# A mixture-of-experts block: tile order, row buffers and the final residual of the tile stage rearranged

## The chip, the cores and the metric

The kernel runs on one core of a Trainium2 chip. The metric is the time of one execution on the device in microseconds (us), less is better. Engines are called as in the profile: PE (TensorE), DVE (VectorE), ACT (ScalarE), POOL (GpSimd) and SP (SyncE, which issues most of the DMAs).

## What is computed

A transformer block over 8 batches of 512 tokens with 128 features, all in fp32. An attention part with modulated layer norms comes first; then the part that matters here, a mixture of 8 experts of which each token takes 2, and a gated residual:

```python
xf = xn.reshape(-1, d)                       # normalised tokens
tp, ti = jax.lax.top_k(probs, K)             # K = 2 of E = 8 experts
tp = tp / (jnp.sum(tp, axis=-1, keepdims=True) + EPS_TOPK)
h = jax.nn.gelu(jnp.einsum('td,efd->tef', xf, W1) + b1, approximate=False)
y = jnp.einsum('tef,edf->ted', h, W2) + b2
out = jnp.einsum('ted,te->td', y, w)         # w: the two weights, 0 elsewhere
...
x = x + gb * (h + out)                       # h: the input of the expert part
```

The kernel computes only the two experts that each token takes.

## The kernel before

The code is written by hand for each engine: every engine has one list of steps in a fixed order, and semaphores hold the lists together. There are three stages.

*Attention and routing.* Per batch: norms, attention, scores, the two experts of each token. POOL scatters each token's normalised row, with the row number of its result and its gate, to the list of its expert in HBM (L395). X keeps the residual; DVE adds the gated input of the expert part to it at the end of this stage (`residual`, counted by `s_res`).

*Tiles.* The lists are cut into tiles, 16 big ones of 512 rows and 7 small ones of 256, and ORDER (L47) says which tile stands at which of the 23 positions. For each position s:
- SP loads the tile's rows into one of XRING = 5 buffers of XI (`tile_rows`, L301) and the expert's weights, 1028 KB, into one of WRING = 3 buffers of WB (`tile_weights`, L291). A row buffer is free when the results of the tile that had it are scattered (wait at L304, its queue entry is shown as L305); a weight buffer is free when `results` of the tile that had it is done (s_ye). The loop is rows s, weights s, rows s+1, and so on, and one wait holds up all behind it.
- PE transposes the rows (`transpose_rows`), multiplies them with W1 in four chunks of 128 hidden features (`first_product`, three matmuls each, as values are split into a high and a low part), and the activated chunks with W2 (`second_product`, three matmuls, LAG = 3 chunks behind the first). Then it transposes the result back (`transpose_results`). Transpositions of both kinds run on L763.
- ACT applies gelu twice to each chunk (L602, L603).
- DVE splits the transposed rows (`rows_split`, L1441 and L1443), makes each chunk's low part (`hidden_lo`, L1452), adds the bias to the result (`results`, L1460) and multiplies the transposed result by the gates (`gated_rows`, L1471), into one of YRING = 3 buffers.
- POOL scatters the gated rows to `parts` in HBM, one DMA for each 128 rows (L404): four for a big tile, two for a small one.

PE's loop before the change (L1045 to L1054), and DVE's (L1718 on):

```python
first_product(s, n)
if n == 0 and s + 1 < TILES:
    transpose_rows(s + 1)
if n == 3 and s >= 1:
    transpose_results(s - 1)
if g >= LAG:
    second_product((g - LAG) // CH, (g - LAG) % CH)
```

```python
hidden_lo(s * CH + n)
if n == 0 and s + 1 < TILES:
    rows_split(s + 1)
if n == 1 and s >= 1:
    results(s - 1)
if n == 3 and s >= 1:
    gated_rows(s - 1)
```

*The last pass.* When all results are scattered, SP loads both parts of each batch (512 KB, L333). DVE adds them (L1478), multiplies by the gate row (L1480) and adds that to X (L1483); SP stores X (L336), 256 KB a batch. Before the tile stage 140 small matmuls (`keep_busy`, L748) keep PE occupied.

Of the kernel before, what the change touches and what calls it, by code (L numbers as in the profile page):

```python
# [10 lines left out]
ACT = mybir.ActivationFunctionType  # L11
ALU = mybir.AluOpType
AX = mybir.AxisListType

P = 128
NB = 8
NJ = 4
TOK = P * NJ
# [3 lines left out]
CH = 4  # L22
LAG = 3
# [17 lines left out]
ROW = P + 4  # L41
# [2 lines left out]
BIG, SMALL = 2 * TOKENS // TOK, E - 1  # L44
TILES = BIG + SMALL
HALF = TOK // 2
ORDER = (0, 1, 16, 2, 3, 17, 4, 5, 18, 6, 7, 19, 8, 9, 20, 10, 11, 21, 12, 13, 14, 15, 22)  # L47
WROW = 4 * TOK + 8
XRING = 5
WRING = 3  # L50
YRING = 3

# [3 lines left out]
def adaln_block(nc, x, wqv, wo, bqv, bo, gb, wg, bg, w12, b1, b2, c_t, wmod, mod_dram, w_dram, out):  # L56
    with ExitStack() as ctx:
        def sb(name, shape, dt=F32):
            return ctx.enter_context(nc.sbuf_tensor(name, shape, dt))

        def sem(name):
            return ctx.enter_context(nc.semaphore(name))
# [5 lines left out]
        X = sb("X", [P, NB * TOK])  # L68
# [18 lines left out]
        IDENT = sb("IDENT", [P, P])  # L87
# [40 lines left out]
        TAB = sb("TAB", [P, 2, TILES], I32)  # L128
        PAD = sb("PAD", [P, NJ, ROW])

        WORK = sb("WORK", [P, 6 * TOK])
        WB = sb("WB", [P, WRING, WROW], F32R)
        XH = sb("XH", [P, 2, TOK], F32R)
        XL = sb("XL", [P, 2, TOK], F32R)
# [5 lines left out]

        WRAW = WORK[:, 0:2 * TOK].rearrange("p (i n) -> p i n", i=2)
        WSP = WORK[:, 2 * TOK:6 * TOK].bitcast(F32R).rearrange("p (i h n) -> p i h n", i=2, h=2)

# [15 lines left out]
        def raw_w1(e):  # L159
# [3 lines left out]
        HF = HT  # L163
        XI = WORK[:, 0:XRING * NJ * ROW].rearrange("p (i n) -> p i n", i=XRING)
        YT = XN[:, 0:2, :]
        YS = V[:, 0:YRING, :].rearrange("p i (q d) -> p i q d", q=NJ)
        PARTS = ARENA[:].rearrange("p (i k n) -> p i k n", i=NB, k=2)

        bank = [ctx.enter_context(nc.psum_tensor(f"bank{k}", [P, 512], F32)) for k in range(8)]
# [38 lines left out]
        ld_wt = [sem(f"ld_wt{k}") for k in range(WRING)]  # L208
        ld_xi = [sem(f"ld_xi{k}") for k in range(XRING)]
        sc_y = [sem(f"sc_y{k}") for k in range(YRING)]  # L210
        ld_pt = [sem(f"ld_pt{k}") for k in range(NB)]
        s_xt, s_xh, s_xl, s_pre, s_gelu, s_hl, s_used, s_ye, s_yt, s_ys, s_o0, s_o1, s_res2, st_out = (
            sem(n) for n in ("s_xt", "s_xh", "s_xl", "s_pre", "s_gelu", "s_hl", "s_used", "s_ye", "s_yt", "s_ys",
                             "s_o0", "s_o1", "s_res2", "st_out"))

        block = ctx.enter_context(nc.Block())

# [5 lines left out]
        def tok(t, j):  # L223
            return t[:, j * P:(j + 1) * P]

        def per_token(t):
            return t.rearrange("p (j d) -> p j d", j=NJ)

        def list_tile(row, nq=NJ):
            return lists[ds(row, P * nq), :].rearrange("(p q) d -> p (q d)", q=nq)  # L230

        def blocks(s):


            return NJ if ORDER[s] < BIG else NJ // 2

        def width(s):
            return blocks(s) * P

        def scattered_rows(s):  # L240


            return sum(16 * blocks(k) for k in range(s % YRING, s + 1, YRING))

        def xs(b):
            return slice(b * TOK, (b + 1) * TOK)
# [3 lines left out]
        def _(sp):  # L250
# [42 lines left out]
            def tile_weights(s):  # L293

                if s >= WRING:
                    sp.wait_ge(s_ye, s - WRING + 1)
                e = sp.value_load(TAB[0:1, 1, ORDER[s]:ORDER[s] + 1], min_val=0, max_val=E - 1)
                sp.dma_start(WB[:, s % WRING, :].bitcast(F32),
                             w_split[ds(e, 1), :, :].rearrange("o p c -> p (o c)")).then_inc(ld_wt[s % WRING], 16)

            def tile_rows(s):  # L301

                if s >= XRING:
                    sp.wait_ge(sc_y[(s - XRING) % YRING], scattered_rows(s - XRING))  # L304
                row = sp.value_load(TAB[0:1, 0, ORDER[s]:ORDER[s] + 1], min_val=0, max_val=NULL)  # L305
                sp.dma_start(XI[:, s % XRING, 0:blocks(s) * ROW], list_tile(row, blocks(s))
                             ).then_inc(ld_xi[s % XRING], 16)

# [177 lines left out]
        def _(act):  # L486
# [104 lines left out]
            def gelus(s):  # L591
                for n in range(CH):
                    g = s * CH + n
                    slot = g % RING
                    if n == 0:
                        act.wait_ge(ld_wt[s % WRING], 16 * (s // WRING + 1))
                    act.wait_ge(s_pre, g + 1)
                    if g >= RING:
                        act.wait_ge(s_used, g - RING + 1)
                    bias = WB[:, s % WRING, 4 * TOK + n:4 * TOK + n + 1].bitcast(F32)  # L600
                    n_rows = width(s)
                    nc.scalar.activation(HF[:, slot, 0:n_rows], bank[slot][:, 0:n_rows], ACT.Gelu, bias=bias)  # L602
                    nc.scalar.activation(HH[:, slot, 0:n_rows], bank[slot][:, 0:n_rows], ACT.Gelu, bias=bias  # L603
                                         ).then_inc(s_gelu, 1)
# [131 lines left out]
            for s in range(TILES):  # L736
                gelus(s)


        @block.tensor  # L740
        def _(pe):
            mm = nc.tensor.matmul
# [11 lines left out]
            for k, col in ((0, 1), (1, 0)):  # L754
                last = mm(bank[0][:, k * NB:(k + 1) * NB], WMOD[:, col * P:(col + 1) * P], SIL[:, 3, :],
                          start=True, stop=True)
# [4 lines left out]
            def transposes(dst, src, count=NJ):  # L761
                for j in range(count):
                    last = nc.tensor.transpose(tok(dst, j), src(j), IDENT[:])  # L763
                return last
# [144 lines left out]
            def transpose_rows(s):  # L909

                pe.wait_ge(ld_xi[s % XRING], 16 * (s // XRING + 1))
                if s > 0:
                    pe.wait_ge(s_xl, s)
                transposes(bank[6], lambda q: XI[:, s % XRING, q * ROW:q * ROW + P], blocks(s)).then_inc(s_xt, 1)
# [16 lines left out]
            def second_product(s, n):  # L931

                g = s * CH + n
                y, hh, hl = (t[:, 0:width(s)] for t in (bank[4 + s % 2], HH[:, g % RING, :], HL[:, g % RING, :]))
                if n == 0 and s >= 2:
                    pe.wait_ge(s_ye, s - 1)
                hi = WB[:, s % WRING, TOK + n * P:TOK + (n + 1) * P]
                lo = WB[:, s % WRING, 3 * TOK + n * P:3 * TOK + (n + 1) * P]
                pe.wait_ge(s_gelu, g + 1)
                mm(y, hi, hh, start=(n == 0), stop=False)  # L940
                mm(y, lo, hh, start=False, stop=False)  # L941
                pe.wait_ge(s_hl, g + 1)
                mm(y, hi, hl, start=False, stop=(n == CH - 1)).then_inc(s_used, 1)  # L943

            def transpose_results(s):

                pe.wait_ge(s_ye, s + 1)
                if s > 0:
                    pe.wait_ge(s_ys, s)
                transposes(bank[7], lambda q: tok(YT[:, s % 2, :], q), blocks(s)).then_inc(s_yt, 1)  # L950
# [94 lines left out]
            for s in range(TILES):  # L1045
                for n in range(CH):
                    g = s * CH + n
                    first_product(s, n)
                    if n == 0 and s + 1 < TILES:
                        transpose_rows(s + 1)  # L1050
                    if n == 3 and s >= 1:
                        transpose_results(s - 1)
                    if g >= LAG:
                        second_product((g - LAG) // CH, (g - LAG) % CH)  # L1054
            for g in range(TILES * CH - LAG, TILES * CH):
                second_product(g // CH, g % CH)
            transpose_results(TILES - 1)


        @block.vector  # L1060
        def _(dve):
            v = nc.vector
# [411 lines left out]
            def combine(b):  # L1474

                both = PARTS[:, b, 0, :]
                dve.wait_ge(ld_pt[b], 16)
                v.tensor_tensor(both, both, PARTS[:, b, 1, :], ALU.add).then_inc(s_o0, 1)  # L1478
                dve.wait_ge(s_o0, b + 1)
                v.tensor_tensor(per_token(both), per_token(both), ROWS[:, b:b + 1, 3, :].to_broadcast([P, NJ, P]),  # L1480
                                ALU.mult).then_inc(s_o1, 1)
                dve.wait_ge(s_o1, b + 1)
                v.tensor_tensor(X[:, xs(b)], X[:, xs(b)], both, ALU.add).then_inc(s_res2, 1)  # L1483

            first_stats(0)
            modulation_columns()
# [231 lines left out]
            for s in range(TILES):  # L1718
                for n in range(CH):
                    hidden_lo(s * CH + n)  # L1720
                    if n == 0 and s + 1 < TILES:
                        rows_split(s + 1)
                    if n == 1 and s >= 1:
                        results(s - 1)
                    if n == 3 and s >= 1:
                        gated_rows(s - 1)
            results(TILES - 1)
            gated_rows(TILES - 1)
            for b in range(NB):
                combine(b)  # L1730
# [31 lines left out]
```

## Time and profile before

| | |
|---|---|
| median of 3 runs | 353.57 us (352.87 to 354.96) |
| the profiled execution | 354.28 us, its span 352.5 us |
| mean granted TensorE clock | 0.864 |
| busy in the span | PE 258.4 us (73%), DVE 248.4 (70%), ACT 199.1 (56%), POOL 147.5 (42%) |
| attention and routing | 0 to about 164 us |
| tiles | 164 to 330 us (PE's last transposition at 321, the last scatter landed at 330) |
| last pass | 330 to 352.5 us |

A row of a timeline gives start and duration in us, then engine, line, operation, tiles and shape; in brackets stands how long the engine was idle before it and what ended that. The shown end of a matmul is modelled, and matmuls overlap, so what one costs is read from the starts of two that follow one another. A row of the chain gives start, duration and engine, tile and line. A row of the waits gives who waited for whom: us in total, times, longest. "DMA to landing" is the time from a DMA's issue to its last byte.

### The profile page before, as it was taken

To read this page: it belongs to the slowest core of one execution; us is meant where nothing else is said; L and a number is where in the kernel's file an instruction comes from. 1 tells how busy PE (TensorE), PEld (TensorE's weight loads), DVE (VectorE), ACT (ScalarE), POOL (GpSimd) and SP (SyncE) were. 2 spreads that over 40 slices of the span, in tenths; PEclk is the share of its full clock that TensorE was granted. 3 is DMA by queue.
4 is the path that set the end of the run, shared out by engine and by line. 5 is a ranking of instruction groups with operands and counts; after the bars stand their busy time and mean duration, and the time that the engine had idled before them with its cause. 6 is when DMAs were issued, how large, how long until landed. Compare 5 with 4: busy or idle time off the path is not lost.

```text
span 352.5 us, 5487 instructions
## 1 busy us (share of the span) xinstructions
PE 258.4 (73%) x1518; PEld 209.2 (59%) x1518; DVE 248.4 (70%) x809; ACT 199.1 (56%) x411; POOL 147.5 (42%) x169
## 2 busy tenths in 40 slices
PE   6569999999596540497798897989798897993000
PEld 3358888887485430385686675867586675772000
DVE  2978989989969958901477576668667576763196
ACT  3488999968666630000577676666666675781000
POOL 4000000575576577770017274553717274457200
PEclk9959999999956555599699999999999999999555
DMA  7699175661027436715525675676575676531494
GB/s 233 184 362 305 46 229 178 211 234 40 23 90 254 157 104 205 262 55 170 189 103 214 200 291 189 226 253 199 189 272 199 191 294 201 166 150 33 154 377 187
DMA packets 30516, 67.17 MB, mean 191 GB/s; under 512 B 6338, under 2 KB 11606, under 8 KB 27414
## 3 DMA queue, kind: packets, MB, share of 16 engines
q1 hardware_dynamic: 25056, 58.20, 48.3%
q0 software_dynamic: 4544, 8.54, 7.2%
q8 instruction: 12, 0.20, 0.2%
q10 hardware_dynamic: 886, 0.10, 0.2%
q14 instruction: 18, 0.15, 0.1%
HBM read 45.31 MB, written 22.41 MB: 192 GB/s over the span
## 4 chain that ended last, share of the span: by engine, by line
PE 28%; DVE 21%; DMA 16%; issue 13%; ACT 9%; POOL 9%; SPq 2%; POOLq 1%; DVEq 0%; ACTq 0%
DMA parts<-V,WORK 7%; DMA WORK<-lists 6%; PE bank L763 5%; POOL lists L395 5%; POOL parts L404 3%; PE bank L943 3%; PE bank L941 3%; PE bank L940 3%; DVE ARENA L1460 3%; DVE ST L1082 2%; ACT XS L578 2%; PE bank L929 2%; PE bank L927 2%; PE bank L928 2%; ACT V L520 2%
## 5 line engine op out<-in xcount | busy, mean ns | idle before, releaser
L404 POOL DMA_INDIRECT parts<-V,WORK x78 | 78.8, 1010 | 90.8 <-DVE V L1471 71.6
L602 ACT ACTIVATE ARENA<-bank,WB 128x512 f32<-128x512 f32 (+1 forms) x92 | 57.5, 625 | 85.3 <-PE bank L929 83.1
L395 POOL DMA_INDIRECT lists<-XS,POS x64 | 64.7, 1011 | 89.6 <-issue 78.4
L1452 DVE TENSOR_TENSOR HL<-ARENA,HH 128x512 fp32r<-128x512 f32 (+1 forms) x92 | 56.2, 610 | 44.6 <-ACT HH L603 42.6
L603 ACT ACTIVATE HH<-bank,WB 128x512 fp32r<-128x512 f32 (+1 forms) x92 | 57.0, 620 | 0.0
L940 PE MATMUL bank<-HH,WB 128*128 128x512 f32 (+1 forms) x92 | 36.7, 399 | 0.0
L763 PE MATMUL bank<-IDENT,ARENA 128*128 128x128 f32 x142 | 24.8, 300 | 15.5 <-DVE ARENA L1460 9.6
L927 PE MATMUL bank<-XH,WB 128*128 128x512 f32 (+1 forms) x92 | 33.9, 369 | 1.6 <-DVE XL L1443 1.6
L929 PE MATMUL bank<-XH,WB 128*128 128x512 f32 (+1 forms) x92 | 33.8, 367 | 0.0
L928 PE MATMUL bank<-XL,WB 128*128 128x512 f32 (+1 forms) x92 | 33.8, 367 | 0.0
L941 PE MATMUL bank<-HH,WB 128*128 128x512 f32 (+1 forms) x92 | 33.1, 360 | 0.0
L943 PE MATMUL bank<-HL,WB 128*128 128x512 f32 (+1 forms) x92 | 33.1, 359 | 0.0
L748 PE MATMUL bank<-IDENT 128*128 128x256 bf16 x152 | 20.4, 305 | 17.2 <-DMA lists<-XS,POS 14.4
L763 PEld LDWEIGHTS bank<-IDENT,ARENA 128*128 128x128 f32 x142 | 17.4, 153 | 25.5 <-DVE ARENA L1460 17.4
L748 PEld LDWEIGHTS bank<-IDENT 128*128 128x128 bf16 x152 | 16.4, 109 | 20.5 <-DMA lists<-XS,POS 14.5
L1441 DVE CAST XH<-bank 128x512 fp32r<-128x512 f32 (+1 forms) x23 | 13.9, 605 | 16.2 <-PE bank L763 16.1
L763 PE MATMUL bank<-IDENT,WORK 128*128 128x128 f32 x78 | 13.2, 286 | 10.3 <-DMA WORK<-lists 10.3
L927 PEld LDWEIGHTS bank<-XH,WB 128*128 128x128 f32 x92 | 17.7, 192 | 4.9 <-issue 1.8
L928 PEld LDWEIGHTS bank<-XL,WB 128*128 128x128 f32 x92 | 17.7, 192 | 3.0
L929 PEld LDWEIGHTS bank<-XH,WB 128*128 128x128 f32 x92 | 17.7, 192 | 2.9
L943 PEld LDWEIGHTS bank<-HL,WB 128*128 128x128 f32 x92 | 17.3, 188 | 2.8
L940 PEld LDWEIGHTS bank<-HH,WB 128*128 128x128 f32 x92 | 17.5, 190 | 1.4
(189 smaller groups left out, 533.4 us busy)
## 6 DMA issues: line engine op xcount, KB each, us to landing
WB<-w_split SPq DMA_DIRECT2D x23, 1028.0 KB, 5.2
w_split<-WORK SPq DMA_DIRECT2D x16, 512.0 KB, 3.1
WORK<-lists SPq DMA_DIRECT2D x16, 264.0 KB, 4.4
WORK<-w SPq DMA_DIRECT2D x16, 256.0 KB, 3.9
ARENA<-parts SPq DMA_DIRECT2D x8, 512.0 KB, 7.4
lists<-PAD SPq DMA_DIRECT2D x9, 264.0 KB, 2.8
ROWS<-mod_dram SPq DMA_DIRECT2D x1, 2240.0 KB, 10.7
X<-x SPq DMA_DIRECT2D x8, 256.0 KB, 5.0
```

The source lines that it names most:

```text
L395: pl.indirect_dma_start(lists, bass.IndirectOffsetOnAxis(POS[:, k, a:a + 1].bitcast(U32), 0), XS[:, k, a, :], None, bounds_check=NULL - 1, ...
L404: pl.indirect_dma_start(parts, bass.IndirectOffsetOnAxis(at, 0), YS[:, s % YRING, q, :], None, bounds_check=2 * TOKENS - 1, oob_is_err=Fal ...
L602: nc.scalar.activation(HF[:, slot, 0:n_rows], bank[slot][:, 0:n_rows], ACT.Gelu, bias=bias)
L603: nc.scalar.activation(HH[:, slot, 0:n_rows], bank[slot][:, 0:n_rows], ACT.Gelu, bias=bias).then_inc(s_gelu, 1)
L763: last = nc.tensor.transpose(tok(dst, j), src(j), IDENT[:])
L927: mm(dst, hi, xh, start=True, stop=False)
L928: mm(dst, hi, xl, start=False, stop=False)
L929: mm(dst, lo, xh, start=False, stop=True).then_inc(s_pre, 1)
L940: mm(y, hi, hh, start=(n == 0), stop=False)
L941: mm(y, lo, hh, start=False, stop=False)
L943: mm(y, hi, hl, start=False, stop=(n == CH - 1)).then_inc(s_used, 1)
L1452: v.tensor_tensor(HL[:, slot, 0:n_rows], HF[:, slot, 0:n_rows], HH[:, slot, 0:n_rows].bitcast(F32), ALU.subtract).then_inc(s_hl, 1)
```

## The change

ORDER puts the first small tile at position 3 instead of 2, the next ones three positions apart, and the last two small tiles at the end. XRING is 7, and WORK grows to hold seven row buffers. On PE `transpose_rows` moves from n == 0 to n == 1, and `transpose_results` behind the second product. On DVE `results` moves from n == 1 to n == 0, behind `rows_split`. In the last pass DVE no longer adds to X: PE copies X of each batch into one of eight PSUM banks by a matmul with the identity (`residual_ahead`, after 48 small matmuls), adds the gated parts by another (`add_gated`), and ACT copies the sum to X (`result`), from where SP stores it.

```diff
-ORDER = (0, 1, 16, 2, 3, 17, 4, 5, 18, 6, 7, 19, 8, 9, 20, 10, 11, 21, 12, 13, 14, 15, 22)
+ORDER = (0, 1, 2, 16, 3, 4, 17, 5, 6, 18, 7, 8, 19, 9, 10, 20, 11, 12, 13, 14, 15, 21, 22)
...
-XRING = 5
+XRING = 7
...
-        WORK = sb("WORK", [P, 6 * TOK])
+        WORK = sb("WORK", [P, max(6 * TOK, XRING * NJ * ROW)])
...
+            def result(b):
+                act.wait_ge(s_sum, b + 1)
+                nc.scalar.activation(X[:, xs(b)], bank[b][:], ACT.Copy).then_inc(s_res2, 1)
+
+            for b in range(NB):
+                result(b)
...
                     first_product(s, n)
-                    if n == 0 and s + 1 < TILES:
+                    if n == 1 and s + 1 < TILES:
                         transpose_rows(s + 1)
+                    if g >= LAG:
+                        second_product((g - LAG) // CH, (g - LAG) % CH)
                     if n == 3 and s >= 1:
                         transpose_results(s - 1)
-                    if g >= LAG:
-                        second_product((g - LAG) // CH, (g - LAG) % CH)
...
+            def residual_ahead(b):
+
+
+                if b == 0:
+                    pe.wait_ge(s_ys, TILES)
+                    pe.wait_ge(s_gelu, TILES * CH)
+                    keep_busy(bank[0], 48)
+                pe.wait_ge(s_res, b + 1)
+                mm(bank[b][:], IDENT[:], X[:, xs(b)], start=True, stop=False, skip_group_check=True)
+
+            def add_gated(b):
+
+                pe.wait_ge(s_o1, b + 1)
+                mm(bank[b][:], IDENT[:], PARTS[:, b, 0, :], start=False, stop=True, skip_group_check=True
+                   ).then_inc(s_sum, 1)
+
+            for b in range(NB):
+                residual_ahead(b)
+            for b in range(NB):
+                add_gated(b)
...
-                dve.wait_ge(s_o1, b + 1)
-                v.tensor_tensor(X[:, xs(b)], X[:, xs(b)], both, ALU.add).then_inc(s_res2, 1)
...
-                    if n == 1 and s >= 1:
+                    if n == 0 and s >= 1:
                         results(s - 1)
```

## Rows read from the trace of the kernel before

**Rows 1.** Stages: PE, PEld, DVE, ACT, POOL busy us (count), PE clock, DMA share, GB/s.

```profile
181.80:300.90 119.10, 102.64 (x556) 82.11 (x555) 82.36 (x145) 79.71 (x144) 61.12 (x60) 1.00 0.65 223
```

**Rows 2.** TensorE's waits from 164 to 322 us: total, times, longest.

```profile
PE bank L763 <- DMA WORK<-lists: 10.3, 8, 2.3
PE bank L763 <- DVE ARENA L1460: 9.6, 21, 0.9
```

**Rows 3.** The waits of SP's queue, whole span.

```profile
SPq L305 <- DMA parts<-V,WORK: 32.1, 11, 5.7
```

**Rows 4.** The chain that ended last: start, us, what.

```profile
200.14 0.66 PE bank L763 x4
...
246.36 5.30 DMA parts<-V,WORK
...
299.67 0.66 PE bank L763 x4
```

**Rows 5.** TensorE's timeline in the tile stage.

```profile
181.78 0.28 PE L927 MATMUL bank<-XH,WB 128*128 128x256 f32 x1
...
182.14 0.60 PE L763 MATMUL bank<-IDENT,WORK 128*128 128x128 f32 x4
182.49 0.48 PE L940 MATMUL bank<-HH,WB 128*128 128x512 f32 x1
...
186.37 0.66 PE L763 MATMUL bank<-IDENT,ARENA 128*128 128x128 f32 x4 [0.49 <-DVE ARENA L1460]
186.78 0.36 PE L940 MATMUL bank<-HH,WB 128*128 128x256 f32 x1
...
187.22 0.39 PE L927 MATMUL bank<-XH,WB 128*128 128x512 f32 x1
...
187.92 0.60 PE L763 MATMUL bank<-IDENT,WORK 128*128 128x128 f32 x4
```

**Rows 6.** Row loads from 176 to 310 us (tile WORK).

```profile
DMA to landing us min/median/max: 2.1/4.4/5.3
```

**Rows 7.** DVE's timeline in the tile stage.

```profile
179.78 0.75 DVE L1460 TENSOR_SCALAR ARENA<-bank,WB 128x512 f32<-128x512 f32 x1
```

**Rows 8.** SP's timeline: issues, merged where they follow one another.

```profile
181.28 0.34 SPq L298 DMA_DIRECT2D WB<-w_split  x1
...
329.97 4.00 SPq L333 DMA_DIRECT2D ARENA<-parts  x8
335.75 14.71 SPq L336 DMA_DIRECT2D out<-X  x8
```

**Rows 9.** Weight loads from 176 to 310 us (tile WB).

```profile
DMA to landing us min/median/max: 4.8/5.2/6.3
```

**Rows 10.** TensorE's timeline around the start of the tile stage.

```profile
146.02 17.64 PE L748 MATMUL bank<-IDENT 128*128 128x256 bf16 x140 [14.38 <-DMA lists<-XS,POS]
...
169.74 1.12 PE L763 MATMUL bank<-IDENT,WORK 128*128 128x128 f32 x4 [2.32 <-DMA WORK<-lists]
...
171.94 0.63 PE L927 MATMUL bank<-XH,WB 128*128 128x512 f32 x1
...
173.22 0.63 PE L927 MATMUL bank<-XH,WB 128*128 128x512 f32 x1
```

**Rows 11.** POOL's timeline, the last scatter.

```profile
327.84 0.97 POOL L404 DMA_INDIRECT parts<-V,WORK  x1 [0.30 <-issue]
```

**Rows 12.** DVE's timeline in the last pass, the first batch's third step.

```profile
335.02 0.69 DVE L1483 TENSOR_TENSOR X<-X,ARENA 128x512 f32<-128x512 f32 x1
```

**Rows 13.** Loads of parts, 325 us to the end (tile ARENA).

```profile
DMA to landing us min/median/max: 3.6/7.4/11.0
```

**Rows 14.** Stages of the last pass, columns as in rows 1.

```profile
334.00:338.00 4.00, 0.00 (x0) 0.00 (x0) 3.86 (x7) 0.00 (x0) 0.00 (x0) 0.50 1.04 389
```

**Rows 15.** Tile X, whole span: duration ns min/median/max, first and last start.

```profile
L842 PE MATMUL bank<-X,IDENT x16: 592/608/1223, 8.2 to 99.5; 128*128 128x512 f32 x16
L567 ACT ACTIVATE X<-bank x8: 576/585/597, 33.1 to 110.8; 128x512 f32<-128x512 f32 x8
```

More of the change, by code:

```diff
@@ L211, in adaln_block @@
         ld_pt = [sem(f"ld_pt{k}") for k in range(NB)]
-        s_xt, s_xh, s_xl, s_pre, s_gelu, s_hl, s_used, s_ye, s_yt, s_ys, s_o0, s_o1, s_res2, st_out = (
+        s_xt, s_xh, s_xl, s_pre, s_gelu, s_hl, s_used, s_ye, s_yt, s_ys, s_o0, s_o1, s_res2, st_out, s_sum = (
             sem(n) for n in ("s_xt", "s_xh", "s_xl", "s_pre", "s_gelu", "s_hl", "s_used", "s_ye", "s_yt", "s_ys",
-                             "s_o0", "s_o1", "s_res2", "st_out"))
+                             "s_o0", "s_o1", "s_res2", "st_out", "s_sum"))
         block = ctx.enter_context(nc.Block())
```

## The prediction

> **What bounds the kernel now.** I read by stages first. In the 119 us from the third tile on to the third from last, TensorE is busy for 102.6 us at a granted clock of 1.00 (the 2.4 GHz level), DVE for 82.4, ACT for 79.7, POOL for 61.1, and the DMA engines have a share of 0.65 [rows 1]. So the stage is TensorE's with holes, and the waits say who makes them: 10.3 us for rows (WORK<-lists, 8 times) and 9.6 us for DVE's L1460, the `results` that a transposition needs (21 times) [rows 2]. The waits of SP's queue show why rows come late: 32.1 us at L305, where a row load waits for the scatter that frees its buffer [rows 3]. The chain shows the round: a scatter that lands 5.30 after 246.36, a row load, a transposition [rows 4]. Three tiles (two big, one small) repeat: from 200.14 to 299.67 there are five such rounds, 19.91 us each [rows 4].
>
> **Tile stage, what TensorE needs.** I call "first product, transposition if any, second product" a quarter; a tile has four. Three big matmuls take 0.70 (187.22 to 187.92), three small 0.36 (181.78 to 182.14), four row transpositions 0.35 (to 182.49), four result transpositions 0.41 (186.37 to 186.78), and the matmul behind either 0.08 more (0.48 for 0.40, 0.36 for 0.28) [rows 5]. Transposing two blocks I take as half. As second products trail by three quarters, a tile's time is a mix with its predecessor:
> - big behind big: 8 x 0.70 + 0.44 + 0.49 = 6.53 (6.31 where the next is small);
> - small behind big: 4 x 0.36 + 3 x 0.70 + 0.36 + 0.44 + 0.49 = 4.83;
> - big behind small: 4 x 0.70 + 3 x 0.36 + 0.70 + 0.44 + 0.25 = 5.27.
>
> A round without waits is 6.31 + 4.83 + 5.27 = 16.41, so 3.5 of 19.91 are holes, about what rows 2 show.
>
> **What goes.** (a) Seven buffers: row load s waits for the scatter of s-7 instead of s-5, two tiles (about 11 us) earlier. The longest wait at L305 is 5.7 [rows 3], so it ends. Next in line on SP's queue is the weight load ahead of it: rows s+1 go out behind weights s, land 4.4 later in the median [rows 6], and by the lengths above are wanted about 1 us after that, in the second quarter now (transpose_rows moves from n == 0 to n == 1). I cost rows at nothing; the cover is this microsecond. (b) `results` moves ahead of the second hidden_lo on DVE, and the result transposition behind the second product on TensorE. L1460 takes 0.75 [rows 7] from about 0.1 after the last second product; the transposition comes 1.4 after that product in big tiles, 0.72 in small ones. So its wait goes in two tiles of three, and 0.3 is left in the small one. Queued behind `results`, which waits for TensorE, are three hidden_lo at 0.7: the first is done 1.7 after the last second product and wanted after 1.9 to 2.6, so nothing waits, with a few tenths to spare. DVE's busy time in a round is 82.4 / 119.1 x 19.91 = 13.8 [rows 1] of 16.4; it fits.
>
> **What comes.** Three weight buffers stay. The load for tile k+3 goes when `results` of k is done: 0.04 + 0.75, then 0.74 to the issue (180.54 to 181.28) [rows 7, 8], then 5.2 to landing (4.8 to 6.3) [rows 9]: 6.75 after the last second product of k. TensorE has until then, where k+1 is small, 0.36 + 0.36 + 0.49 + 5.27 = 6.48: a wait of 0.27. Where k+2 is small it is 0.70 + 0.70 + 0.49 + 4.83 = 6.72: 0.03. At the shortest landing both are nothing, at the longest 1.4 + 1.1. The row wait hides this today. I take 0.6 a round, near the median, as delays add on one side only. A round is then 16.41 + 0.3 + 0.6 = 17.3 (ends 16.4 and 19.2).
>
> **The sum to the last pass.** Today the third tile starts at 181.78 [rows 5]. It starts 0.9 earlier: today three first products run behind the wait that ends at 169.74, at the low clock (three matmuls in 1.28, 171.94 to 173.22) [rows 10]; in the new order one of them is done before it. So 180.9. Then come five rounds (positions 2 to 16) and four big tiles (17 to 20, 3 x 6.53 + 6.31 = 25.9), and position 21 starts at 180.9 + 86.5 + 25.9 = 293.3. From there POOL sets the end, as today: by the order on DVE the results of position 19 reach it about 2.6 later, then there are 4 + 4 + 2 + 2 scatters 1.27 apart (0.97 busy, 0.30 idle) [rows 11]. The last starts at 2.6 + 11 x 1.27 = 16.6, and the loads of parts follow 2.13 behind it (327.84 to 329.97) [rows 8, 11]. They start at 293.3 + 18.7 = 312.0 instead of 329.97: 18.0 saved.
>
> **The last pass.** Today it takes 22.6 us from 329.97 to the end of the span. The stores are issued 2.05 apart, to 350.1 [rows 8]; that is DVE with three steps a batch, of which the change takes L1483's 0.69 [rows 12]. Left is 1.36. But the parts of the first batch land 3.6 after their issue, and those of the last 11.0 after theirs, which is 14.5 behind the first issue [rows 8, 13]: 1.56 apart, at 389 GB/s with a DMA share of 1.04 [rows 14]. So the loads would lead, not DVE: last landing 14.5, two DVE steps 1.4, then a new tail: an identity matmul of 0.6 to 1.2 (L842 has this shape, at either clock), ScalarE's copy of 0.6 (as L567) [rows 15], 0.3 of handing over, and 2.4 for the store to the end as today. I take 1.2 for the matmul, since a batch asks TensorE for under half of its time. That is 20.4: 2.2 saved (2.8 at the high clock).
>
> The Trainium skill, "DMA: Bandwidth & Descriptors", section "Bandwidth", says that the HBM side binds such transfers at about 358 GB/s for a core. The 389 of this trace is above it, so the trace decides; by the page's figure the last landing would come an estimated 1.2 later, and 1.0 would be saved.
>
> The 48 fillers and eight residual matmuls stand in POOL's tail: 48 x 0.126 (140 took 17.64 [rows 10]) and 8 x 0.6 after the last gated rows, near 293.3 + 11.6 = 304.9, end near 316; the first add is wanted at 312.0 + 5.0 = 317. Cost nothing. At the low clock throughout, all doubled, they would end near 327, and the eight adds behind them, 1 apart, some 7 later than counted: that is the other end. I take nothing, as TensorE worked until 1 us before them.
>
> **Total.** 18.0 + 2.2 = 20.2. The profiled execution took 354.28 (its span is 352.5, the rest lies around it), 0.7 above the median of 353.57. 354.28 - 20.2 = 334.1; I give 334.0. A measurement of this kernel can tell about 0.5%, 1.8 us.
>
> **Rivals.**
> - *The weight ring sets the pace.* If landings are near the longest seen (6.3), as the same bytes pass in 13% less time, a round is 19.2: 5 x 1.9 = 9.5 more, 343.5. For it: the DMA share of 0.65 would be 0.75. Against: the landings keep near their median of 5.2 today. 0.15.
> - *The last pass gives nothing, or loses:* fillers and residuals at the low clock hold the adds up, 336.2 (gain void) to 341 (7 lost). 0.08.
> - *The scatter still paces the stage* through the three result buffers that `gated_rows` waits for (YRING is not changed). A round stays 19.9: 13 more, 347; with the last pass void too and the second buffer late in the streak, no change. Against: by the terms above a scatter has landed some 7 us before its buffer is wanted. 0.06.
> - *Slower: the clock falls at the weight waits.* The row wait of 2.3 us [rows 2] is followed by nine matmuls at half speed [rows 10], some 1.8 lost. Where a weight wait reaches that length, it costs 2.0 more than I counted and these 1.8. To be slower than before by more than can be told, 22 must go: it decides from six of the eleven places on; at six it is 334 + 23 = 357. Against: waits of up to 1 us leave the clock at 1.00 now [rows 1]. 0.03.
>
> **Numbers.** The forecast has 0.68 and 329 to 339 (329.5 with no new wait). The range, 329 to 343, adds nearly half of the first rival and the second; it leaves out the last two, the rest of the first and a little below, 0.2. Faster 0.94 (forecast, first two rivals, half of the third), same 0.03, slower 0.03.
>
> **What would show it.** Right: the loads of parts issued near 312, no wait of TensorE for WORK<-lists, none for L1460 in big tiles, rounds of 17.3, short waits of the first product for WB<-w_split, no SP wait at the row load; in the last pass the last store issued some 3.5 behind the last landing. Wrong: rounds over 18.5, a granted clock under 1.00 in the tile stage, TensorE waiting for hidden_lo, or a last landing later than 14.5 behind the first issue.

## The result and the profile after

The changed kernel takes 330.41 us (median of 4 runs, 328.35 to 331.3), the kernel before beside it 354.26: a ratio of 0.9331, 95% interval 0.926 to 0.9402. The forecast was 334.0, its range 329 to 343. Ratios, here and below, leave out executions that are over 1.5% longer than the fastest of the same kernel; medians have them all.

| | before | after | after, profiled again |
|---|---|---|---|
| span | 352.5 | 326.6 | 329.4 |
| first row transposition starts | 164.21 | 160.29 | 163.71 |
| from there to the third tile's first product | 17.57 | 14.11 | 14.28 |
| from the first row transposition to the first load of parts | 165.76 | 145.06 | 145.24 |
| round, mean of four (positions 5 to 17) | 19.83 | 17.12 | 17.37 |
| last pass: first load of parts to the end | 22.57 | 21.24 | 20.43 |

The last column is a second profile of the same kernel (run e0 below). The tile stage is 20.7 and 20.5 shorter, the last pass 1.3 and 2.1. The 3.9 by which the first profile's tile stage begins earlier lie ahead of all changed steps, and the second profile shows 0.5.

Page of the changed kernel: busy time and share, then TensorE's granted clock in 40 slices of the span (tenths of full speed; 9 is 90% or more).

```profile
span 326.6 us, 5648 instructions
...
PE 272.3 (83%) x1598; PEld 217.1 (66%) x1598; DVE 241.4 (74%) x801; ACT 203.3 (62%) x419; POOL 151.9 (47%) x169
...
PEclk9969999999978755569989999999999999999989
```

TensorE rises from 73% to 83% of the span, but 22.45 us of its 272.3 are the small matmuls and residual matmuls added in the last pass (297.55 us to the end), so the share says little of the tile stage. The stretch that answers to [rows 1], from the third tile to the last weight load, same columns:

```profile
174.40:286.40 112.00, 108.70 (x589) 90.53 (x588) 87.24 (x153) 86.71 (x153) 69.00 (x65) 1.00 0.73 252
```

TensorE is now busy for 97% of it (86% in [rows 1]) at a granted clock of 1.00, the 2.4 GHz level: most of the holes are gone. What is left of them stands in TensorE's waits from 160 to 310 us (total, times, longest), to be held against [rows 2]:

```profile
PE bank L934 <- DMA WB<-w_split: 2.6, 3, 1.1
...
PE bank L770 <- DMA WORK<-lists: 1.3, 1, 1.3
PE bank L770 <- DVE ARENA L1488: 0.6, 1, 0.6
```

Rows: 8 waits before, one now, and that one is the very first row load. `results` (now L1488): 21 waits before, one now, for the last tile; this view leaves out waits under 0.15, and such a short one stays in each small tile (e4, below). New are three waits for weights (WB); the second profile has two, 1.9 in all. In the waits of SP's queue the row load (L305, 32.1 us in [rows 3]) has no entry any more; the weight load is what SP waits with:

```profile
SPq L297 <- DVE ARENA L1488: 79.9, 20, 10.2
```

The chain that ended last no longer goes through scatters to row loads, as in [rows 4], but through weight loads:

```profile
186.02 6.25 DMA WB<-w_split
231.86 6.20 DMA WB<-w_split
254.96 5.80 DMA WB<-w_split
...
308.37 11.18 DMA ARENA<-parts
```

### The profile page after: what moved, and what is told of

Its sections match the earlier page's. It is cut to its first block, busy times and chain, and to the rows that moved or that the text cites. A ratio compares the mean times of both kernels' runs of the same rounds, so it can differ in the third digit from the quotient of the medians.

```text
span 326.6 us, 5648 instructions
## 1 busy us (share of the span) xinstructions
PE 272.3 (83%) x1598; PEld 217.1 (66%) x1598; DVE 241.4 (74%) x801; ACT 203.3 (62%) x419; POOL 151.9 (47%) x169
## 4 chain that ended last, share of the span: by engine, by line
PE 37%; DVE 15%; DMA 15%; ACT 11%; issue 10%; POOL 9%; SPq 2%; POOLq 1%; DVEq 0%; ACTq 0%
DMA WB<-w_split 6%; POOL lists L395 5%; PE bank L770 5%; PE bank L934 5%; PE bank L936 4%; PE bank L935 4%; PE bank L950 4%; PE bank L947 4%; PE bank L948 4%; DMA ARENA<-parts 3%; DMA WORK<-w 3%; POOL parts L404 3%; ACT V L520 3%; DVE ST L1110 2%; ACT XS L578 2%
## 5 line engine op out<-in xcount | busy, mean ns | idle before, releaser
L404 POOL DMA_INDIRECT parts<-V,WORK x78 | 82.6, 1059 | 66.1 <-DVE V L1499 47.4
L1480 DVE TENSOR_TENSOR HL<-ARENA,HH 128x512 fp32r<-128x512 f32 (+1 forms) x92 | 53.5, 607 | 19.9 <-ACT HH L603 19.2
L755 PE MATMUL bank<-IDENT 128*128 128x256 bf16 x200 | 25.2, 292 | 17.5 <-DMA lists<-XS,POS 14.2
L934 PE MATMUL bank<-XH,WB 128*128 128x512 f32 (+1 forms) x92 | 35.6, 387 | 4.2 <-DMA WB<-w_split 2.6
L947 PE MATMUL bank<-HH,WB 128*128 128x512 f32 (+1 forms) x92 | 34.9, 380 | 0.0
L755 PEld LDWEIGHTS bank<-IDENT 128*128 128x128 bf16 x200 | 20.7, 105 | 21.3 <-DMA lists<-XS,POS 14.2
L936 PE MATMUL bank<-XH,WB 128*128 128x512 f32 (+1 forms) x92 | 33.6, 365 | 0.0
L948 PE MATMUL bank<-HH,WB 128*128 128x512 f32 (+1 forms) x92 | 33.1, 360 | 0.0
L770 PE MATMUL bank<-IDENT,ARENA 128*128 128x128 f32 x142 | 23.1, 285 | 6.3 <-ACT ARENA L520 4.9
L770 PEld LDWEIGHTS bank<-IDENT,ARENA 128*128 128x128 f32 x142 | 17.6, 147 | 11.7 <-ACT ARENA L520 5.6
L1488 DVE TENSOR_SCALAR ARENA<-bank,WB 128x512 f32<-128x512 f32 (+1 forms) x23 | 15.4, 668 | 10.3 <-PE bank L950 10.2
L934 PEld LDWEIGHTS bank<-XH,WB 128*128 128x128 f32 x92 | 17.6, 191 | 7.8 <-DMA WB<-w_split 3.3
L741 ACT ACTIVATE X<-bank 128x512 f32<-128x512 f32 x8 | 4.8, 598 | 24.2 <-PE bank L1079 24.2
L936 PEld LDWEIGHTS bank<-XH,WB 128*128 128x128 f32 x92 | 17.6, 191 | 2.9
L950 PEld LDWEIGHTS bank<-HL,WB 128*128 128x128 f32 x92 | 17.3, 188 | 2.9
L935 PEld LDWEIGHTS bank<-XL,WB 128*128 128x128 f32 x92 | 17.6, 192 | 2.4
```

The lines of the kernel that those rows point to most:

```text
L404: pl.indirect_dma_start(parts, bass.IndirectOffsetOnAxis(at, 0), YS[:, s % YRING, q, :], None, bounds_check=2 * TOKENS - 1, oob_is_err=Fal ...
L934: mm(dst, hi, xh, start=True, stop=False)
L935: mm(dst, hi, xl, start=False, stop=False)
L936: mm(dst, lo, xh, start=False, stop=True).then_inc(s_pre, 1)
L1480: v.tensor_tensor(HL[:, slot, 0:n_rows], HF[:, slot, 0:n_rows], HH[:, slot, 0:n_rows].bitcast(F32), ALU.subtract).then_inc(s_hl, 1)
```

## The experiments

Line numbers are those of each run's own kernel; an edit can shift them by a line or two. "Stage" is the time from the first row transposition to the first load of parts, which leaves out what executions differ by ahead of the tiles.

### Which part brings the tile stage's 20 us

**e1: the seven buffers alone**, all else as before (`XRING = 7` and the larger WORK in the kernel before).

> The kernel before with seven row buffers and nothing else of the change. Theory (row waits and result waits are two separate holes, each for its own part of the change): TensorE's waits for WORK<-lists go, the result waits (0.16, 0.49 and 0.87 in a round, and some 0.17 of drain each) stay, so a round is 16.4 + 2.0 + 0.3 = 18.7 us instead of 19.9 and the kernel takes about 346 us (343 to 349). Rival (the buffers are the whole gain): rounds near 17.2 and about 333 us.

Measured: 345.49, ratio 0.9759 (0.9691 to 0.9826); stage 157.71, 8.05 less than before; last pass 22.64. The wait at L305 is gone from SP's queue. TensorE's waits from 164 to 322 us:

```profile
PE bank L763 <- DVE ARENA L1460: 10.4, 22, 0.9
PE bank L763 <- DMA WORK<-lists: 3.1, 2, 2.0
```

The row waits are down from 10.3, the waits for `results` are all there. The time and the rounds (18.5, mean of the five from position 2 to 17) are those of the theory.

**e2: five buffers, everything else changed.**

```diff
-XRING = 7
+XRING = 5
```

> The changed kernel with five row buffers again. Theory: row loads wait for the scatter of s-5 as before; only about 0.7 us is taken out of that loop of five tiles by the later row transposition, so rounds stay near 19.5 us and the kernel takes about 346 us (342 to 349). Rival (the new orders alone hide the row loads): about 331 to 334 us.

Measured: 341.45, ratio 0.9617 (0.9526 to 0.9707); stage 157.42, 8.34 less than before. TensorE's waits in the same stretch, and the row load's wait in SP's queue:

```profile
PE bank L770 <- DMA WORK<-lists: 10.0, 6, 2.4
PE bank L934 <- DMA WB<-w_split: 4.2, 7, 1.5
...
SPq L305 <- DMA parts<-V,WORK: 48.6, 13, 6.6
```

A mirror of e1: the waits for `results` are gone, the row waits stay, and the queue's wait at L305 is longer than before (48.6 against 32.1). The time is a little under the 342 to 349 expected: rounds took 18.9 (mean of five), not 19.5, and the third tile starts 14.45 after the first row transposition instead of 17.57, which the expectation left out. Alone the parts are worth 8.05 and 8.34, together 20.5 to 20.7, some 4 more than their sum. Part of what one change takes away comes back as another wait: in e1 the waits for `results` grow by 0.8, in e2 there are 4.2 for weights. The mean of the five rounds is 19.77 before, 18.52 in e1, 18.91 in e2 and 17.28 with both.

**e6 and e7: one order put back.** In e6 the places of the steps on TensorE and DVE, in e7 the tile order:

```diff
-                    if n == 1 and s + 1 < TILES:
+                    if n == 0 and s + 1 < TILES:
                         transpose_rows(s + 1)
-                    if g >= LAG:
-                        second_product((g - LAG) // CH, (g - LAG) % CH)
                     if n == 3 and s >= 1:
                         transpose_results(s - 1)
+                    if g >= LAG:
+                        second_product((g - LAG) // CH, (g - LAG) % CH)
...
-                    if n == 0 and s >= 1:
+                    if n == 1 and s >= 1:
                         results(s - 1)
```

```diff
-ORDER = (0, 1, 2, 16, 3, 4, 17, 5, 6, 18, 7, 8, 19, 9, 10, 20, 11, 12, 13, 14, 15, 21, 22)
+ORDER = (0, 1, 16, 2, 3, 17, 4, 5, 18, 6, 7, 19, 8, 9, 20, 10, 11, 21, 12, 13, 14, 15, 22)
```

> The changed kernel with the old orders of steps on TensorE and DVE (row transposition in the first quarter, result transposition ahead of the second product, results behind the second hidden_lo). Theory: the result waits return, rounds of about 18.6 us instead of 17.2, and the kernel takes about 338 us (336 to 341). Rival (with rows in time the orders do not matter): no difference to 330 us.

> The changed kernel with the old order of tiles. Theory: rounds cost the same, but a big tile stands last but one, so POOL ends 2.3 us later behind the last tile's start: about 333 us. Rival (the order of tiles is worth nothing): 330 us.

Measured, e6: 339.04, ratio 0.9588 (0.9524 to 0.9653); stage 154.62; the waits for `results` are back:

```profile
PE bank L770 <- DVE ARENA L1488: 8.9, 17, 0.9
```

e7: 330.67, ratio 0.9406 (0.9352 to 0.946); stage 144.83, which is the changed kernel's 145.06 and 145.24. So the rival holds: the new tile order is worth nothing beside the new step order. Without that (e1 to e6) it is 3.1 in the one profile of each; why there, was not tried. The step order on top of the buffers (e1 to e7) is worth 12.9; which of its three moves brings how much was not tried.

### The last pass

**e3: DVE's old last pass under the new tile stage** (`result`, `residual_ahead` and `add_gated` not called).

```diff
-            for b in range(NB):
-                residual_ahead(b)
-            for b in range(NB):
-                add_gated(b)
...
+                dve.wait_ge(s_o1, b + 1)
+                v.tensor_tensor(X[:, xs(b)], X[:, xs(b)], both, ALU.add).then_inc(s_res2, 1)
```

> The changed kernel with the old last pass: DVE adds X again, TensorE and ScalarE do nothing there. Theory (parts loads lead in the last pass, so 0.69 us a batch off DVE is worth only the end): 1.3 to 2.2 us slower than the changed kernel, about 332 us, the last parts landing some 14.5 us after the first issue. Rival (DVE led the old pass, 8 x 0.69 gained): 5 us slower, about 336 us. Second rival (nothing gained): no difference.

Measured: 332.72, ratio 0.9369 (0.9291 to 0.9447), not to be told from the changed kernel by the times alone. The stages tell more: stage 145.31, last pass 22.77. SP's queue, parts loaded and results stored:

```profile
308.93 3.98 SPq L333 DMA_DIRECT2D ARENA<-parts  x8
314.90 14.71 SPq L336 DMA_DIRECT2D out<-X  x8
```

The last parts land 13.4 after 308.93, yet the last store is issued only at 329.3: with three steps a batch DVE sets the pace, 2.05 a batch. So the theory that the loads lead the old pass is wrong, and of its rival, DVE, 4 us are seen rather than 5 (22.77 against the 18.8 below). In the kernel with four weight buffers (e4, below) the loads land 1.35 apart and the last at 13.1; there the stores are issued at the pace of the loads:

```profile
307.07 4.00 SPq L333 DMA_DIRECT2D ARENA<-parts  x8
313.97 9.81 SPq L336 DMA_DIRECT2D out<-X  x8
```

That last pass takes 18.81, 3.8 less than the old one's 22.57. It is also what e2, e6 and e7 show (18.8 to 18.9). Where it takes longer, DVE waits for a load; the changed kernel, DVE's timeline:

```profile
312.81 0.69 DVE L1506 TENSOR_TENSOR ARENA<-ARENA 128x512 f32<-128x512 f32 x1 [1.10 <-DMA ARENA<-parts]
...
319.58 0.69 DVE L1506 TENSOR_TENSOR ARENA<-ARENA 128x512 f32<-128x512 f32 x1 [1.33 <-DMA ARENA<-parts]
```

Two such slips are the 2.4 between 18.8 and 21.24.

**e5: the stores held back** until all parts have landed, to see whether stores delay the loads.

```diff
+            for b in range(NB):
+                sp.wait_ge(ld_pt[b], 16)
             for b in range(NB):
                 sp.wait_ge(s_res2, b + 1)
```

> The changed kernel with the stores of the last pass held until all parts have landed. Theory (parts that land late, 15.5 us after the first issue in one profile and 13.1 in two, are not held up by stores but by single slow DMA engines): parts land no earlier than 13.1, the stores start later, and the last pass takes 0 to 1.5 us longer, 330 to 332 us. Rival (stores take the bandwidth of parts): the last parts land near 13.1 and the kernel gains 1 to 2 us, 328 to 329 us.

Measured: 331.44, ratio 0.9348 (0.9279 to 0.9416), not to be told from the changed kernel; last pass 21.53 in the profile, which is of the longest of its six executions (333.21). The third batch's parts slip all the same, and the first store is issued only at 324.23:

```profile
317.47 0.69 DVE L1508 TENSOR_TENSOR ARENA<-ARENA 128x512 f32<-128x512 f32 x1 [1.23 <-DMA ARENA<-parts]
```

So this slip comes without stores. The other three profiles with slips have a second one, at the seventh batch, when stores have been issued; that one is missing here, so whether stores have a part in it is not shown. What makes the slips stays open (that single DMA engines are slow, as the theory has it, is not shown); they are in 4 of the 12 profiles of this study (last landing at 14.1 to 15.5; 13.1 to 13.4 in the other eight), that of the kernel before among them.

**e0: the changed kernel again**, to see what of the first profile repeats.

> The changed kernel once more, beside the three below. Its first profile had the stage ahead of the tiles 3.9 us shorter than before, though the change touches nothing there, and a last pass of 21.2 us. Theory (both are scatter from execution to execution): this profile starts the tiles near 163 to 165 us, needs 145 us from there to the first parts load, and 18.8 us for the last pass, as two profiles of the first four runs did; about 330 us in the median. Rival (the change shifts something in the first stage): the tiles start near 160 us again.

Measured: 330.19, ratio 0.9387 (0.9338 to 0.9437); the stages are in the table on top. The tile stage repeats within 0.2, the stage ahead of it does not (160.29 and 163.71), and the last pass took 20.43, not the 18.8 expected, with slips of 1.2 and 0.6.

### The weight ring, and the start of the tile stage

**e4: four weight buffers.** The fourth takes the space of WORK's split weights, and the row buffers move to ARENA.

```diff
-WRING = 3
+WRING = 4
...
-        XI = WORK[:, 0:XRING * NJ * ROW].rearrange("p (i n) -> p i n", i=XRING)
+        XI = ARENA[:, 2 * G * TOK:2 * G * TOK + XRING * NJ * ROW].rearrange("p (i n) -> p i n", i=XRING)
```

> The changed kernel with four weight buffers instead of three (row buffers moved to free space in ARENA, the split weights of the first stage to the fourth buffer; same work). Theory (the weight round is what is left between rounds of 17.2 and TensorE's 16.4): TensorE's waits for WB<-w_split go, rounds of 16.5 us, about 3 to 4 us faster than the changed kernel: 327 us. Rival (the next in line, row loads or DVE, take the place): rounds stay at 17.2 and the time at 330 us.

Measured: 327.23, ratio 0.9291 (0.9241 to 0.934). No wait for WB is left in the rounds, and a round is 16.55, 0.6 to 0.8 shorter. Of the 3 or so that five rounds then give, the stage shows only 1.1 to 1.3 (143.97), because the third tile starts 16.56 after the first row transposition, where it was 14.11. TensorE's timeline there:

```profile
163.09 0.66 PE L770 MATMUL bank<-IDENT,ARENA 128*128 128x128 f32 x4 [0.98 <-DMA ARENA<-lists]
165.36 0.47 PE L934 MATMUL bank<-XH,WB 128*128 128x512 f32 x1 [1.60 <-DVE XL L1471]
...
166.37 0.61 PE L935 MATMUL bank<-XL,WB 128*128 128x512 f32 x1
166.78 0.63 PE L936 MATMUL bank<-XH,WB 128*128 128x512 f32 x1
168.58 1.11 PE L770 MATMUL bank<-IDENT,ARENA 128*128 128x128 f32 x4 [1.17 <-DMA ARENA<-lists]
169.35 0.78 PE L934 MATMUL bank<-XH,WB 128*128 128x512 f32 x1
169.92 0.63 PE L935 MATMUL bank<-XL,WB 128*128 128x512 f32 x1
```

and in the changed kernel:

```profile
160.29 0.66 PE L770 MATMUL bank<-IDENT,WORK 128*128 128x128 f32 x4 [1.31 <-DMA WORK<-lists]
162.56 0.77 PE L934 MATMUL bank<-XH,WB 128*128 128x512 f32 x1 [1.60 <-DVE XL L1471]
163.12 0.63 PE L935 MATMUL bank<-XL,WB 128*128 128x512 f32 x1
...
165.36 0.78 PE L770 MATMUL bank<-IDENT,WORK 128*128 128x128 f32 x4
165.89 0.47 PE L934 MATMUL bank<-XH,WB 128*128 128x512 f32 x1
166.20 0.40 PE L935 MATMUL bank<-XL,WB 128*128 128x512 f32 x1
```

The second row transposition comes 5.5 after the first in e4 and 5.1 in the changed kernel: the second tile's rows land about then. In e4 TensorE begins its six matmuls at 0.40, the last two run at 0.6, it waits 1.17, and the nine matmuls behind the wait still run slow (0.63). So the clock fell before that wait, not in it. In the changed kernel all six run at 0.63, just fill the time to the landing, and those that follow run at 0.40. The granted clock of both, in stretches (columns as in [rows 1]), the changed kernel and then e4:

```profile
160.00:165.40 5.40, 3.51 (x11) 2.29 (x11) 1.38 (x2) 1.13 (x2) 0.00 (x0) 0.71 0.87 320
165.40:175.00 9.60, 9.60 (x49) 7.98 (x49) 8.03 (x13) 8.65 (x15) 0.00 (x0) 0.99 0.27 106
```

```profile
163.00:166.30 3.30, 1.60 (x8) 1.26 (x9) 1.38 (x2) 0.00 (x0) 0.00 (x0) 1.00 0.86 280
166.30:173.20 6.90, 5.73 (x16) 4.18 (x16) 3.37 (x5) 4.59 (x8) 0.00 (x0) 0.51 1.01 394
```

So the low level (1.2 GHz) cost the changed kernel nothing, as it fell into time that had to pass anyway. The trace of e5, which has the changed kernel's tile stage, shows the same start without it; the third line is a stretch as in [rows 1]:

```profile
166.34 0.47 PE L936 MATMUL bank<-XH,WB 128*128 128x512 f32 x1 [1.60 <-DVE XL L1473]
169.01 0.66 PE L772 MATMUL bank<-IDENT,WORK 128*128 128x128 f32 x4 [1.03 <-DMA WORK<-lists]
160.00:175.00 15.00, 11.62 (x71) 9.01 (x69) 6.41 (x10) 7.02 (x12) 0.00 (x0) 1.00 0.58 205
```

There TensorE waits 1.03, the clock stays at 1.00 on both sides of the wait, and the third tile starts at 14.02; in e2, after a wait of 1.25, also at a clock of 1.00, at 14.45. A wait of this length by itself costs little or nothing, then. In e4 the low clock lay on the work behind the wait: from the second row transposition to the third tile it took 11.07, against 9.04 in the changed kernel. That is 2.0 of the 2.3 to 2.5 by which e4's start is longer; the rest is the later landing. What makes the clock fall in one execution and not in another was not found.

**e8 and e10: the start mended,** in the changed kernel (e8) and with four weight buffers (e10): the second tile's rows ahead of its weights, and small matmuls where TensorE stood idle.

```diff
             tile_rows(0)
-            tile_weights(1)
             tile_rows(1)
+            tile_weights(1)
...
-            keep_busy(bank[0], 140)
+            keep_busy(bank[0], 148)
             transpose_rows(0)
+            keep_busy(bank[7], 12)
```

> The changed kernel with the start of the tile stage mended: SyncE issues rows(1) ahead of weights(1), and TensorE runs 8 more fillers ahead of the first row transposition and 12 behind it, where it stood idle 1.3 and 1.6 us in the changed kernel. There the six first products behind the idle 1.6 us took 0.63 us each where later ones take 0.40, and results(0) released weights(3) 14.1 to 14.25 us after the first row transposition. Theory (what is left of the start is TensorE's clock after its idle time): the first products run at 0.40 from the start, results(0) come 1.5 to 2 us earlier (12.2 to 12.7 us after the first row transposition), the rounds stay at 17.0 to 17.3, the time is 328 to 329. Rival (the start is paced by the ScalarE and VectorE chain behind each tile, or the clock falls all the same): results(0) at 14, the time 330 to 331.

> Four weight buffers (as in the run before, 327.23) and the mended start together. In the run with four weight buffers results(0) came only 15.8 us after the first row transposition: TensorE waited 1.17 us for rows(1), and ten products after that took 0.63 us. Theory: both parts add, results(0) at 12.2 to 12.9, rounds of 16.55, so the tile stage is some 3 us shorter than with four weight buffers alone, and the time is 324 to 325. Rival (with no weight wait left, POOL's scatters or VectorE set the pace, and an earlier start is given back before the last scatter): 327.

Measured, e8: 328.38, ratio 0.9276 (0.9219 to 0.9333). The interval overlaps the changed kernel's first one (0.926 to 0.9402) and lies just under its second (0.9338 to 0.9437), so a gain in time is not settled. The only profile is of the longest of its six executions (331.04): stage 144.84, third tile at 14.28. In it the theory fails, though the median lies in its 328 to 329: there is no gain at the start. The trace shows how:

```profile
165.44 1.05 PE L770 MATMUL bank<-IDENT,WORK 128*128 128x128 f32 x4 [2.17 <-DMA WORK<-lists]
166.29 2.77 PE L755 MATMUL bank<-IDENT 128*128 128x256 bf16 x12
168.70 0.61 PE L934 MATMUL bank<-XH,WB 128*128 128x512 f32 x1
```

TensorE was idle 2.17 ahead of the first transposition, the fillers behind it ran slow (2.77 for twelve, at a granted clock of 0.50), and the first product came 3.26 after that transposition instead of 2.27; from that product to the third tile it took 11.03 instead of 11.84. The two nearly balance. The other five executions (323.89 to 329.67) have no profile.

e10: **323.7** (322.58 to 329.88), ratio 0.9196 (0.9143 to 0.9248), the fastest here. The start:

```profile
162.32 1.47 PE L755 MATMUL bank<-IDENT 128*128 128x256 bf16 x12
164.08 0.47 PE L934 MATMUL bank<-XH,WB 128*128 128x512 f32 x1 [0.29 <-DVE XL L1472]
...
168.53 0.47 PE L934 MATMUL bank<-XH,WB 128*128 128x512 f32 x1 [0.30 <-DMA WB<-w_split]
...
171.57 0.66 PE L770 MATMUL bank<-IDENT,ARENA 128*128 128x128 f32 x4 [0.71 <-DMA ARENA<-lists]
```

All products run at 0.40, but the first tile's `results` are done 13.3 after the first row transposition, not 12.2 to 12.9 as expected, and the third tile still starts at 14.10: a short wait at 168.53 and one of 0.71 for the third tile's rows take the gain. That is 2.5 better than e4's 16.56, and the stage is 141.55, 2.4 shorter than e4's 143.97: nothing of it is given back later, as the rival had it. But e2 and e5 kept the high clock there without fillers, and e4 and e10 have one profile each, so how much of the 2.5 the fillers bring is not shown. The rest between the two spans (322.5 and 325.9) lies ahead of the tiles (161.82 against 163.09).

## Why the prediction was right, and where it was off

- **What goes** was right in kind and place. No wait at L305, one row wait (the first), and of the waits for `results` only a long one behind the last tile and the short ones forecast for the small tiles. That each half alone brings only 8 is e1 and e2; the prediction made no claim on them.
- **The round** was right: 17.3 forecast, 17.12 and 17.37 measured (17.28 and 17.25 over all five rounds). Its parts: 16.41 without waits and 0.3 for a result transposition in the small tile make 16.71, against 16.55 in e4, where no weight wait is left. The 0.3 is there, in each small tile. TensorE and DVE in e4:

```profile
190.15 0.28 PE L950 MATMUL bank<-HL,WB 128*128 128x256 f32 x1
190.57 0.66 PE L770 MATMUL bank<-IDENT,ARENA 128*128 128x128 f32 x4
189.76 0.75 DVE L1488 TENSOR_SCALAR ARENA<-bank,WB 128x512 f32<-128x512 f32 x1 [0.33 <-PE bank L950]
```

  The transposition starts 0.42 after the matmul ahead of it, where matmuls of this size follow one another by 0.12, and just behind `results`; so the small tile takes 5.11, forecast 4.83 + 0.3. The big tiles took a little less than forecast, 6.25 for 6.31 and 5.20 for 5.27. For weights 0.6 was taken, against 0.57 to 0.82 (17.12 and 17.37 less 16.55). That was the tile stage's one term for which the trace of before had no row, and its middle value held. It comes as three waits in the first profile and two in the second, the longest 1.1 and 1.4, not as 0.6 in each round.
- **From the third tile to the loads of parts** the sum gave 312.0 - 180.9 = 131.1; measured are 305.35 - 174.40 = 130.95 and 130.96 in the second profile. In it the piece from position 21 on was 18.7 and is 18.94.
- **The step that failed** is "It starts 0.9 earlier". The third tile starts 3.5 and 3.3 earlier (17.57 against 14.11 and 14.28). I let the wait of 2.32 for the second tile's rows [rows 10] stand, with the low clock behind it, and counted only that one first product would be done ahead of it (how the 1.28 of that product became 0.9, the prediction does not say). In the changed kernel the wait is gone: two quarters' first products, run at the low clock, fill it, and what follows runs at 0.40, where nine matmuls at 0.63 followed it before. So 2.6 of the tile stage's 2.7 beyond the forecast 18.0 come from here (2.4 of 2.5 in the second profile). It is the clock behind the wait that counts, not the wait: with the low clock there, as in e4, the start is 16.56, 1.0 under the kernel before and close to the 0.9 forecast; with a wait and the high clock, as in e5, it is 14.02. The low clock lay behind the wait in all three profiles with the old step order (before, e1, e6; third tile at 17.2 to 17.6) and in one of nine with the new (14.0 to 14.8 in the other eight); why is not shown.
- **The last pass:** 2.2 saved was forecast; 1.3 and 2.1 are measured in this kernel and 3.8 where the loads land evenly. "The loads would lead" was right: DVE takes each batch within 0.1 of its landing. What was mis-sized is "last landing 14.5", a single profile's value of a quantity that goes from 13.1 to 15.5; "a last landing later than 14.5", one of the signs of being wrong, came in both profiles (15.5 and 14.7). The tail behind it was 1.4 + 1.2 + 0.6 + 0.3 + 2.4 = 5.9, and is 5.7 (21.24 - 15.50, and 18.81 - 13.10). In it the 1.2 for the identity matmul, meant as the price at the low clock, was right by luck. Each of these matmuls stands in the trace as two records (x16 for eight batches in [rows 15] too), and the two take 1.13 at a granted clock of 1.00; the changed kernel:

```profile
310.40 1.13 PE L1079 MATMUL bank<-ARENA,IDENT 128*128 128x512 f32 x2 [0.56 <-DVE ARENA L1508]
```

  So the 0.6 for the high clock, and the 2.8 saved with it, were a reading of half a matmul. The fillers and residual matmuls cost nothing, as forecast: they are done before the first add. Where the clock falls to 0.73 in the changed kernel's last pass (314 to 318), that costs nothing either: the tail behind the last landing is 5.7 there and in e4, where the clock is 1.00.
- **The rivals.** The weight ring as pace-maker (19.2 a round) did not come, although the DMA share rose to 0.73, near the 0.75 I named: the loads' landing is 4.7/5.0/6.2 (min/median/max) from 170 to 300 us, close to [rows 9]. The scatter as pace-maker did not come, with `YRING` at 3 in all runs. The clock did not fall at the weight waits (1.00 over the stretch), none of which reached the 2.3 that this rival needed.

The stretches of e4's last pass, columns as in [rows 1]:

```profile
310.00:314.00 4.00, 2.90 (x7) 0.83 (x6) 3.22 (x5) 0.60 (x1) 0.00 (x0) 1.00 1.05 395
314.00:318.00 4.00, 3.31 (x7) 0.89 (x6) 3.90 (x7) 1.79 (x3) 0.00 (x0) 1.00 1.04 386
```

The loads run at 386 to 395 GB/s here. The Trainium skill, "DMA: Bandwidth & Descriptors", section "Bandwidth", gives about 358 GB/s as the bound of the HBM side for a core, and in its table of single-core loads also 425 for 16 MB, a size that no run here has; the trace is above the first figure again, and the sum by the measured rate was the one to make.

Together: 20.7 + 1.3 + 3.9 (ahead of the tiles) = 25.9, the difference of the spans; in the second profile 20.5 + 2.1 + 0.5 = 23.1. Forecast were 18.0 + 2.2. The median is 3.6 under the forecast: about 2.5 of that is the start, and the rest is less than what executions differ by ahead of the tiles (starts from 160.3 to 165.4).

## What to carry to other kernels

Where two waits take turns on one engine, removing either alone brings less than its share of the idle time: here 8 and 8, and 20.7 together. So sum the time without any wait first (16.41 a round), then put back only the waits that the new order would have, from the longest loop of buffer, load and last use (here the three weight buffers, worth 0.6 to 0.8 a round). And look at the first tiles by themselves: there a load's landing sets the pace, and an engine that reaches it earlier may only wait. What the wait then costs is read from the clock behind it: 0.3 us or nothing where it stayed at 1.00 (e2, e5), 2.0 us where it had fallen (e4).

## What was not expected of the hardware

- Work at the low clock can be free: six first matmuls at 0.63 just reached the landing of the next rows, and the third tile started at 14.11; with the same six at 0.40 and a wait of 1.03 behind them (e5) it started at 14.02.
- At the same place in the same steps the granted clock fell in some executions and not in others: it stayed at 1.00 in e2 and e5, through waits of 1.25 and 1.03, and in e4 it fell ahead of a wait of 1.17 and was still low for nine matmuls behind it.
- Twelve small matmuls behind an idle time of 2.17 and one transposition took 2.77 (granted clock 0.50), and 1.47 (1.00) where no idle time stood ahead of them.
- Eight loads of 512 KB, the same in each kernel, land 1.35 apart, with the last 13.1 to 13.4 after the first issue in eight profiles, but with slips of 0.6 to 1.4 and the last at 14.1 to 15.5 in four. One slip came before any store was issued; the cause is open.
- The stage ahead of the tiles, which no edit was meant to touch, took from 160.3 to 165.4 over twelve profiles, more than several of the effects studied. The stage measured from the first row transposition was 145.06 to 145.88 in the four profiles with the changed tile stage (after, e0, e3, e5), and told apart what the medians could not.
